# Layer 3 mixer: convolution taps read from PSUM, edge columns on GpSimd, another order of fills

**Profiler page.** One profiled execution on the slowest core, in us unless ns is written; L12 is line 12 of the kernel. 1 busy time (PEld: TensorE's weight loads), 2 busy tenths in 40 slices (PEclk: granted clock), 3 DMA queues, 4 the chain that ended last, 5 costly groups with the idle time before them and its releaser, 6 DMA issues. The chain is left out here.

```text
span 2184.9 us, 23776 instructions; the slowest of 8 cores (2169.3 to 2184.9 us)
## 1 busy us (share of the span) xinstructions
PE 1872.4 (86%) x6873; PEld 846.8 (39%) x6873; DVE 1665.6 (76%) x2316; ACT 1271.5 (58%) x2365; POOL 1153.9 (53%) x717
## 2 busy tenths in 40 slices
PE   7889898988888987779699999987887888988778
PEld 3333333333333332223244444433643444444334
DVE  4899999999999999748578888854037988887241
ACT  5666666666666666333355555541048888887320
POOL 1799999999999999829200000021003555555210
PEclk9999999999999999899799999998978988898789
DMA  4344544444444455200060000004805223321054
GB/s 93 135 169 169 157 162 155 155 155 156 155 155 161 157 158 164 77 0 1 1 216 1 1 1 1 1 1 124 281 18 141 78 78 102 101 78 49 0 182 147
DMA packets 87823, 225.91 MB, mean 103 GB/s; under 512 B 16678, under 2 KB 43022, under 8 KB 69262
## 3 DMA queue, kind: packets, MB, share of 16 engines
q1 hardware_dynamic: 86170, 224.38, 32.6%
q10 hardware_dynamic: 1524, 0.02, 0.0%
HBM read 222.15 MB, written 2.23 MB: 103 GB/s over the span
## 5 line engine op out<-in xcount | busy, mean ns | idle before, releaser
L1079 DVE TENSOR_TENSOR_SCAN m_state<-m_fade_ps,m_carried,m_driven 128x512 f32<-128x512 f32 x512 | 622.2, 1265 | 15.5 <-ACT m_fade_ps L1008 15.5
L1140 POOL TENSOR_TENSOR m_seen<-m_state,m_c_wide 128x1024 f32<-128x1024 f32 x256 | 599.7, 2355 | 44.5 <-DVE m_state L1079 38.1
L909 PE MATMUL m_y_ps<-m_seen,k_ident 128*128 128x512 f32 x1024 | 503.2, 621 | 41.5 <-POOL m_seen L1140 41.5
L1008 ACT ACTIVATE m_fade_ps<-m_dt,m_decay 128x512 f32<-128x512 f32 x512 | 349.0, 691 | 243.2 <-DVE m_state L1079 241.1
L909 PEld LDWEIGHTS m_y_ps<-m_seen,k_ident 128*128 128x128 f32 x1024 | 194.3, 196 | 324.2 <-issue 226.6
L1517 ACT ACTIVATE at_weight<-at_score_ps,at_below 128x512 f32<-128x512 f32 x256 | 176.2, 688 | 146.1 <-PE at_score_ps L1477 115.4
L1067 DVE TENSOR_TENSOR m_driven<-m_dtu_ps,m_b_wide 128x1024 f32<-128x1024 f32 x192 | 230.6, 1201 | 18.6 <-ACT m_dtu_ps L959 17.6
L223 POOL TENSOR_TENSOR k_x<-k_x,f_raw 128x512 f32<-128x512 f32 x8 | 12.5, 1558 | 357.5 <-DVE f_raw L217 357.5
L1529 DVE TENSOR_TENSOR at_w_low<-at_weight,at_w_high 128x512 f16<-128x512 f32 x256 | 177.3, 693 | 8.8
L1108 POOL TENSOR_TENSOR m_driven<-m_dtu,m_b_wide 128x1024 f32<-128x1024 f32 x64 | 150.7, 2354 | 36.3 <-POOLq L36 36.3
L872 PE MATMUL m_pre_ps<-l_normed,m_wconv_t 128*128 128x512 f32 x240 | 126.1, 622 | 32.0 <-ACT m_u L944 25.6
(11 more groups left out here) (451 smaller groups left out, 3271.3 us busy)
## 6 DMA issues: line engine op xcount, KB each, us to landing
m_b_wide<-rows_dram SPq DMA_DIRECT2D x64, 1024.0 KB, 6.6
m_c_wide<-rows_dram SPq DMA_DIRECT2D x64, 1024.0 KB, 5.7
f_ring<-in_L_ffn_weight SPq DMA_DIRECT2D x96, 512.0 KB, 11.2
s_wide<-sf_rows SPq DMA_DIRECT2D x8, 1024.0 KB, 6.0
s_wide<-sb_rows SPq DMA_DIRECT2D x8, 1024.0 KB, 5.7
f_ring<-in_L_ffn_weight SPq DMA_DIRECT2D x32, 256.0 KB, 5.8
s_pairs<-sf_rows SPq DMA_DIRECT2D x16, 256.0 KB, 7.1
s_pairs<-sb_rows SPq DMA_DIRECT2D x16, 256.0 KB, 6.9
```

Of the source, the lines that this page charges most:

```text
L909: nc.tensor.matmul(y_ps[h][:], const.ident[:], seen[:, n % AHEAD, h, :], start=False, stop=(n == NS - 1)).then_inc(y_done, 1)
L1008: nc.scalar.activation(ring_bank(q, n, h)[:], dt[q % 2][:, h, :], ACT.Exp, scale=decay[:, h, n:n + 1]).then_inc(fade_done, 1)
L1079: nc.vector.tensor_tensor_scan(state[:, n % AHEAD, h, :], ring_bank(q, n, h)[:], driven[:, s % DRIVES, h, :], carried[q % 2][:, h, n:n + 1 ...
L1140: nc.gpsimd.tensor_tensor(seen[:, n % AHEAD, :, :], state[:, n % AHEAD, :, :], c_wide[g % 2][:, s % ROWS, :].unsqueeze(1).to_broadcast([CH ...
```

**Timings so far.**

| What | Value |
|---|---|
| Median of the timed runs | 2196.35 us |
| The profiled execution: time, span of its slowest core (core 1) | 2186.72 us, 2184.9 us |
| Spans of all cores | 2169.3 to 2184.9 us |
| Busy share of the span: PE, DVE, ACT, POOL | 86%, 76%, 58%, 53% |
| Convolution taps of this mixer on VectorE (L2392) | first at 1632.9 us, last at 1998.6 us |
| One of the 72 backward taps: shortest, median, longest | 750, 1098, 1759 ns |

**Computes.**

```python
def _mamba3(x, in_proj, conv_w, conv_b, A_log, dt_bias, D, norm_w, out_proj):
    z, xbc, dt = jnp.split(x @ in_proj, [D_INNER, D_INNER + CONV_DIM], axis=-1)   # 256, 384, 4
    xp = jnp.pad(xbc, ((0, 0), (K - 1, 0), (0, 0)))                               # K = 4 taps
    conv = sum((xp[:, i:i + l, :] * conv_w[:, i] for i in range(K))) + conv_b
    xbc = jax.nn.silu(conv)
    xh, Bm, Cm = jnp.split(xbc, [D_INNER, D_INNER + D_STATE], axis=-1)
    ...
    y = _ssd(xh, dt, A, Bm, Cm) + xh * D[None, None, :, None]
    yg = y.reshape(b, l, D_INNER) * jax.nn.silu(z)
    yn = yg * jax.lax.rsqrt(jnp.mean(yg * yg, -1, keepdims=True) + EPS) * norm_w
    return yn @ out_proj
```

**Change tried.** The SBUF copy of the three convolved groups goes. Tap 0 (ScalarE) and taps 1 to 3 (VectorE) read the group straight from its PSUM bank, each over the 509 to 512 columns for which it needs no column of the tile before. ScalarE keeps the last three columns of each group, and GpSimd works out from them what the three edge columns get (six small instructions for a tile, one at the first tile of a direction). A bank is free only after the third of VectorE's taps. X1 and BC are now filled one tile later, behind the first and the second chunk's inputs; the three taps of a group are done in one go; Z1 is filled behind the second chunk's outputs instead of ahead of them.

```diff
-    def tap(r, k):
-        return TAPS - 1 - k if way(r).back else k
+    EDGE = TAPS - 1
+
+    def spans(r, k):
+
+        shift = EDGE - k
+        late, early = slice(shift, TILE), slice(0, TILE - shift)
+        return (early, late) if way(r).back else (late, early)
+
+    def edge(r):
+        return slice(TILE - EDGE, TILE) if way(r).back else slice(0, EDGE)
...
     with Part(nc, "s") as part:
-        xbc = part.sb("xbc", [CH, CONV, TILE + TAPS - 1])
+        tails = part.sb("tails", [CH, 2, CONV, EDGE])
+        halo = [part.sb(f"halo{k}", [CH, CONV, EDGE - k]) for k in range(EDGE)]
         conv = part.sb("conv", [CH, CONV, TILE])
...
+        CONVOLVED = ("X0", "X1", "BC")
+        ORDER = ("X1", "BC", "Z0", "Z1", "MS", "X0", "OUT")
+        FILLS = [(-2, "X0"), (-1, "X1"), (-1, "BC"), (-1, "Z0"), (-1, "Z1"), (-1, "X0"),
+                 (0, "X1"), (0, "BC"), (0, "Z0"), (0, "Z1"), (0, "X0")]
         FILLS += [(t, what) for t in range(1, ALL - 2) for what in ORDER]
-        FILLS += [(ALL - 2, what) for what in ("Z0", "Z1", "MS", "OUT")]
+        FILLS += [(ALL - 2, what) for what in ("X1", "BC", "Z0", "Z1", "MS", "OUT")]
...
+            if what in CONVOLVED:
+                return conv_done, convolved(t, what)
...
                 def tile(t, k):
                     before, after_this, after_next = t > 0, t < ALL - 1, t < ALL - 2
                     chunk_in(t, k, 0)
+                    if after_this:
+                        prepare(t, "X1", t + 1, 1 - k)
                     if before:
                         chunk_out(t - 1, 1 - k, SUBS - 1)
                     chunk_in(t, k, 1)
+                    if after_this:
+                        prepare(t, "BC", t + 1, 1 - k)
                     chunk_out(t, k, 0)
                     if after_this:
                         prepare(t, "Z0", t + 1, 1 - k)
                     chunk_in(t, k, 2)
+                    chunk_out(t, k, 1)
                     if after_this:
                         prepare(t, "Z1", t + 1, 1 - k)
-                    chunk_out(t, k, 1)
                     if before:
                         mean_square(t, k, "MS", t - 1)
                     chunk_in(t, k, 3)
                     if after_next:
                         prepare(t, "X0", t + 2, k)
                     chunk_out(t, k, 2)
-                    if after_next:
-                        prepare(t, "X1", t + 2, k)
-                    if after_next:
-                        prepare(t, "BC", t + 2, k)
                     if before:
                         project(t, k, "OUT", t - 1)
...
                 def taken(t, k, what, n):
-                    r = t + 2
-                    if n == 0:
-                        wait_past(act, tail_done, r + 1)
+                    r = t + (2 if n == 0 else 1)
                     wait_past(act, pre_filled, fill(t, what) + 1)
-                    here = 0 if way(r).back else TAPS - 1
-                    nc.scalar.activation(xbc[:, n, here:here + TILE], bank(t, k, what)[:], ACT.Copy).then_inc(pre_drained, 1)
-                    wait_past(act, pre_drained, drains(t, what) + 1)
 
                     wait_past(act, silu_done, SILUS * r)
-                    nc.scalar.activation(conv[:, n, :], xbc[:, n, tap(r, 0):tap(r, 0) + TILE], ACT.Identity,
+                    wait_past(act, halo_done, r)
+                    last3 = slice(0, EDGE) if way(r).back else slice(TILE - EDGE, TILE)
+                    nc.scalar.activation(tails[:, r % 2, n, :], bank(t, k, what)[:, last3], ACT.Copy).then_inc(tail_saved, 1)
+                    out, src = spans(r, 0)
+                    nc.scalar.activation(conv[:, n, out], bank(t, k, what)[:, src], ACT.Identity,
                                          bias=way(r).conv_b[:, n:n + 1], scale=way(r).conv_w[:, n, 0:1]).then_inc(tap0_done, 1)
...
                 def tile(t, k):
                     before, after_this, after_next = t > 0, t < ALL - 1, t < ALL - 2
+                    if after_this:
+                        taken(t, k, "X1", 1)
                     decays(t, k, 2)
+                    if after_this:
+                        taken(t, k, "BC", 2)
                     if before:
                         squares(t - 1)
                     decays(t, k, 3)
@@ -2336,22 +2354,19 @@
                         rstds(t, k, "MS", t - 1)
                     if after_next:
                         taken(t, k, "X0", 0)
-                        taken(t, k, "X1", 1)
                     if after_this:
                         decays(t + 1, 1 - k, 0)
-                    if after_next:
-                        taken(t, k, "BC", 2)
                     if after_this:
                         decays(t + 1, 1 - k, 1)
 
...
                 def convolve(r, n, js):
                     for j in js:
                         if j == 1:
+                            dve.wait_ge(halo_done, r + 1)
                             wait_past(dve, tap0_done, CONV * r + n + 1)
                         else:
                             wait_past(dve, conv_step, (CONV * r + n) * (TAPS - 2) + j - 1)
                         done = conv_step if j < TAPS - 1 else conv_done
+                        out, src = spans(r, j)
                         nc.vector.scalar_tensor_tensor(
-                            out=conv[:, n, :], in0=xbc[:, n, tap(r, j):tap(r, j) + TILE], scalar=way(r).conv_w[:, n, j:j + 1],
-                            in1=conv[:, n, :], op0=ALU.mult, op1=ALU.add).then_inc(done, 1)
+                            out=conv[:, n, out], in0=bank(r - (2 if n == 0 else 1), 0, CONVOLVED[n])[:, src],
+                            scalar=way(r).conv_w[:, n, j:j + 1], in1=conv[:, n, out], op0=ALU.mult, op1=ALU.add
+                        ).then_inc(done, 1)
...
@@ -2458,28 +2464,20 @@
                     if before:
                         skip(t, t - 1, 1 - k)
                     if after_this:
-                        convolve(t + 1, 1, (1,))
+                        convolve(t + 1, 1, (1, 2, 3))
                     chunk_in(t, k, 1)
-                    if after_this:
-                        convolve(t + 1, 1, (2, 3))
                     chunk_out(t, k, 0)
                     if after_this:
                         convolve(t + 1, 2, (1, 2, 3))
-                    if after_next:
-                        tail(t + 2)
                     chunk_in(t, k, 2)
                     chunk_out(t, k, 1)
                     chunk_in(t, k, 3)
                     if after_next:
-                        convolve(t + 2, 0, (1,))
+                        convolve(t + 2, 0, (1, 2, 3))
                     chunk_out(t, k, 2)
-                    if after_next:
-                        convolve(t + 2, 0, (2, 3))
-
...
+                def edges(r):
+
+                    w, at = way(r), edge(r)
+                    if r % NT == 0:
+                        wait_past(pool, silu_done, SILUS * r)
+                        nc.gpsimd.tensor_copy(conv[:, :, at], w.conv_b[:].unsqueeze(2).to_broadcast([CH, CONV, EDGE])
+                                              ).then_inc(halo_done, 1)
+                        return
+                    done = 5 * (r - 1 - (r - 1) // NT)
+                    pool.wait_ge(tail_saved, CONV * r)
+                    for m in range(EDGE):
+                        width = EDGE - m
+                        src = slice(0, width) if w.back else slice(m, EDGE)
+                        nc.gpsimd.tensor_tensor(halo[m][:], tails[:, (r - 1) % 2, :, src],
+                                                w.conv_w[:, :, m:m + 1].to_broadcast([CH, CONV, width]), ALU.mult
+                                                ).then_inc(halo_step, 1)
+                    for m in range(1, EDGE):
+                        width = EDGE - m
+                        dst = slice(m, EDGE) if w.back else slice(0, width)
+                        pool.wait_ge(halo_step, done + 2 + m)
+                        nc.gpsimd.tensor_tensor(halo[0][:, :, dst], halo[0][:, :, dst], halo[m][:], ALU.add
+                                                ).then_inc(halo_step, 1)
+                    pool.wait_ge(halo_step, done + 5)
+                    wait_past(pool, silu_done, SILUS * r)
+                    nc.gpsimd.tensor_tensor(conv[:, :, at], halo[0][:],
+                                            w.conv_b[:].unsqueeze(2).to_broadcast([CH, CONV, EDGE]), ALU.add
+                                            ).then_inc(halo_done, 1)
...
                     if before:
@@ -2571,6 +2596,8 @@
                     fade(t, k, 2)
                     leave(t, k, 2)
                     fade(t, k, 3)
+                    if after_next:
+                        edges(t + 2)
                     if before:
                         norm(t - 1)
                     leave(t, k, 3)
```

(58 more changed lines are left out.)

**Effect.** Run time went up by 1.8%.

The kernel became slower. The changed kernel takes 2248.58 us (median of 4 runs, 2224.77 to 2370.75) beside 2195.25 us before; the ratio of the undisturbed runs is 1.0178, with a 95% interval of 1.0126 to 1.0231.

The account below looks back on a forecast made before the run. Three engines near their limit and the fixed order were taken to bound the 24.2 us tile; next limit near 21 us, with remaining waits 22.6 us. Saving 1.6 us times 15 tiles, 24 us, gives 2172 us, between 2154 and 2191 us.

Parts of the forecast that it names:

- Less work per engine: Per tile: VectorE's nine taps save 0.325 us each, 2.9 us; ScalarE's three copies shrink to about 0.2 us each, 1.1 us less.
- The next limit is ScalarE or a throttled TensorE, near 21 us: Per tile after the change: ScalarE busy about 20.3 us, TensorE 21.3 us at clock 0.86; with waits left, 22.6 us.
- The clock as a tax on density: On TensorE: a granted clock that falls as TensorE gets denser would eat part of the 24 us gain; no size given.
- VectorE's wait for tap 0: In each tile VectorE waits about 0.8 us for ScalarE's tap 0, part of what the fixed order costs.
- The strongest other side: Banks held until VectorE's third tap, X0's taps ahead of the third state update: period up 0.9 us, about 2210 us; slower: 0.07.

**Why the prediction was wrong.**

**The main cause.** The change made the kernel 1.8% slower (ratio 1.0178) because TensorE's idle time, 3.1 us per tile before and 5.8 us after, now comes for the most part in one piece at the place in each tile where it costs most: in the chain of dependent steps, right ahead of the output projection. TensorE waits there 3.6 us for GpSimd's norm (0.6 us before). In eleven of 13 tiles of one core its granted clock is then 1.2 instead of 2.4 GHz, and the projection (2.6 to 3.8 us instead of 1.98 us), the chunk inputs behind it, and often the first state and output matmuls of the tile run in part or wholly at half speed. Two matmuls without use in that wait, and nothing else altered, brought the kernel to 0.9994 of the time before (0.9952 to 1.0035); the time from the first to the last convolution tap of core 0 (the stage), 364.7 us in the kernel before, went from 408.8 to 372.4 us, and the projection back to 1.98 us. The two tiles of the changed kernel that kept the full clock took 24.45 us, as the tiles with the added matmuls do.

**Which part of the change did it.** For the larger part, Z1's fill behind the second chunk's outputs. With it ahead of them TensorE stands 2.7 us at Z1 for the last tap of BC, everything behind is later, and it reaches the projection 0.5 to 1.2 us before the norm is ready, at full clock. With that line alone put back the kernel took 2195.88 and 2196.87 us, beside 2178.91 to 2197.73 us before, and the stage 382.4 us on core 0: 26.4 of the 44.1 us lost. Tiles then took 25.19 us in the mean, 0.7 us more than with the added matmuls, so the remaining waits weren't free.

**Less work per engine: right.** The forecast was that a tap with one operand in PSUM takes 744 ns instead of 1069 ns, and that ScalarE has 1.1 us less per tile. Measured: 750 ns, and 3 x (583 + 816) - 3 x (168 + 771) = 1380 ns. GpSimd gained too (its multiplication by the gate went from 1495 to 1275 ns), and its six edge instructions take 0.2 us each. The Trainium skill, page "SBUF — State Buffer", section "Who interferes with whom", says that a VectorE instruction with two SBUF inputs contends with a GpSimd instruction that reads SBUF, and one with at most one such input does not; the trace agrees: taps took 743 to 1762 ns before and 740 to 752 ns after (core 0).

**"The next limit is ScalarE or a throttled TensorE, near 21 us": this step failed.** It summed busy time per engine and forecast 22.6 us per tile; the tiles took 26.75 us in the mean. The tile is paced by one chain across the engines: rstd (ScalarE), norm (GpSimd), output projection and chunk inputs (TensorE), VectorE's link (from its first step on the first chunk, s_cb, to the end of s_mix on the second), then ScalarE's decays and gates, and rstd again. The chain already took 24.2 us before, with 0.7 us of it VectorE's own backlog (its first step began 1.77 us after the projection ended, and 1.09 us after it in the run with the added matmuls), so nearly all the time saved lay outside it. Of the nine shorter taps only those of X1 stand in the chain, and there the change put three (2.31 us) where one had been (1.39 us): VectorE's link grew from 7.2 to 8.75 us. At full clock the backlog's 0.7 us and 0.6 us between VectorE's link and rstd are gained, that 1.55 us is lost, and the chain takes 24.45 us; so even without the half clock there would have been no gain.

**The clock as a tax on density: the wrong sign.** The prediction feared a lower clock as TensorE gets denser. The mean granted clock of the stage hardly moved (0.89 from 1650 to 2000 us before, 0.88 from 1650 to 2040 us after); what moved is where the low stretch falls. In the tiles shown the half clock came with or just behind waits of TensorE (3.6 us ahead of the projection after; 1.3 and 0.7 us before), and the run with more work for TensorE had a clock of 0.99 over twelve tiles. The Trainium skill, page "TensorE: Matmul & The Clock Gate", section "HAM oscillation — how this bites in real kernels", describes waits between bursts of matmuls that put the clock back each time; by that, what helps is shorter waits or work in them, and the run with two added matmuls agrees.

**One row read by half.** The prediction put VectorE's wait for tap 0 (ScalarE's product, ahead of the other taps) at 0.8 us per tile. The 12.2 us of its row belong to the eight backward tiles alone, so it was 1.5 us. No term of its sum was worked out from it.

**The strongest other side was half right.** It named held banks and taps in the way of the state update, for 2210 us. Held banks do bound what can be done: with X1's taps split as before, VectorE's link fell to 7.2 us, but the fill of Z1 came so late that the kernel took 1.0282 of the time before; with X1 filled ahead of the projection, TensorE waited 78.3 us for taps and the ratio was 1.0400. But what the changed kernel lost beyond 7.7 us of the stage is the clock's, which that sentence left out.

**What stays open.** The new order costs 3.3% with the old copies (1.0332) and 1.8% with the reads from PSUM (1.0178). Whether the reads from PSUM help in the old order of fills wasn't tried; the taps would then hold the bank that the output projection needs, and what that costs isn't shown. Nor is it shown why the half clock spared two tiles, in which TensorE waited 3.6 and 3.4 us.

**What to carry to other kernels.**

Before costing a change by busy time, follow the one chain that comes round in every tile, by the timeline from an instruction to its next instance, and count only what the change takes from or adds to it. Then look where TensorE's waits fall in that chain. Here a wait of 3.6 us ahead of a 2 us projection was followed, in eleven of 13 tiles, by 0.6 to 1.8 us more on the projection and 1.6 to 4.1 us more on the tile; a wait of 2.7 us earlier in the tile left the projection at full clock, for 0.7 us more per tile. If such a wait can't be moved, try matmuls into a bank that is about to be overwritten: two of them in each tile kept the clock up and were worth 36 us of the stage here (408.8 to 372.4 us).

**What the runs showed of the hardware that was not expected.**

Moving one fill of 1.1 us by one step changed the stage by 26 us on core 0 (408.8 to 382.4 us), for the most part through the place of the half clock. The half clock outlasts the projection: in tiles in which it covered the projection wholly (3.8 us), VectorE's link was 10.4 us instead of 8.75 us, and the tile took 28.5 us where it takes 24.45 us at full clock. The mean granted clock tells little of this: 0.89 before and 0.88 after. And in the changed kernel's profiled execution VectorE's first tap fell at 1621.1 us on core 0 and at 1644.1 us on core 5 (1619.3 and 1619.8 us before), ahead of the tiles. The run with the added matmuls had such late cores too (1646.3 us on core 0, 1621.2 us on core 4). These 24 us are in the 2239.52 us of that execution and not in the 44.1 us of the stage; what sets the late cores apart stays open.
